# Moving a residual addition from GpSimd into TensorE's PSUM accumulation, in the first block of a four-block transformer kernel

## Chip, cores and metric

## What is computed

The input `x` has 4096 rows (8 x 512 tokens) of 128 float32 numbers. Four blocks follow one another, each with a layer norm ahead of it and a residual around it. Blocks 2 and 4 are a mixture of eight experts, block 3 is an attention. The change touches block 1 alone, which is (shortened):

```
def block1(x, params, w1, b1, w2, b2, gamma1, beta1, gamma2, beta2):
    attn_out = cumprod(cos(x.reshape(B, T, H, dk)), axis=-1).reshape(B, T, C)
    x1 = layer_norm(x + attn_out, gamma1, beta1)
    q = cumprod(cos(x1[..., :16]), axis=-1)
    h = einsum('btq,fq->btf', q, w1) + b1          # 512 wide
    ffn_out = einsum('btf,cf->btc', relu(h), w2) + b2
    return layer_norm(x1 + ffn_out, gamma2, beta2)

x = x + block1(layernorm(x), ...)
```

The layer norm has the form z * gamma + beta, so x1 is `z1 * gamma1 + beta1`, and what block 1 adds to x is `z2 * gamma2 + beta2`.

## The kernel before, in words

A group is 512 tokens, kept as 128 partitions x 4 tiles x 128 columns. There are eight groups, and block 1 works on them in pairs (q = 0 and 1). Each engine has its own program, written out by hand; the engines meet at semaphores. `run_pairs` calls `first_block` five times on every engine: once with the head alone (pair 0, the preamble), three times with head and tail (the head of pair i+1 and the tail of pair i; I call this a round), and once with the tail alone (pair 3). `late` marks the calls that also finish the pair before: layer norm "n" of the new x, its store, its transposes and the router's logits.

The order of one round, on each engine:

- VectorE (DVE): statistics of x (L864, "stats_x") and of the pair before ("stats_n"); then it waits for ScalarE's normalised x (`turns_ready`), rounds it (L900), subtracts (L903), takes the magnitude (L854); waits for ScalarE's cosine; seven products along each head (L915); x + attention (L920, into `sm`); its statistics ("stats_a"). Then the tail: it waits for the FFN (`ffn_psum`), adds the PSUM bank `TB[q]` and `x1b[q]` (L929), and takes "stats_s". Then gamma1 times the normalised `sm` (L882, which gives `x1g_ready`), the angles of the 16 FFN inputs (L940 to L950), the logits (L957), gamma2 times the normalised `x1b` (L882 again, `x2g_ready`), the products of the 16 cosines (L971), and their split into bfloat16 parts (L983 to L996, `qsplit_ready`).
- GpSimd (POOL): for each of the norms x, n, a, s a power (-0.5) of four columns and a product (L493, L494). Then two full-width additions of the tail, `xn = x1b + xb_all` (L510), and two of the head, `x1b = sm + (b2 + beta1)` (L519). `xb_all` is x + beta2, made once in the preamble by eight full-width additions (L527) after the first two of L519.
- ScalarE (ACT): copies the transposed split out of PSUM (L666), `relu(0)` (two of L661), the normalised x of the next pair (L654, eight), `relu(1)`, the cosine (L676), norm n (L654 into `xf`), two copies of x (L680), two copies of transposes (L683), norm a (L654 into `sm`), norm s (L654 into `x1b`), the cosine of the 16 angles (L691).
- TensorE (PE): eight transposes of the split (L1344, after `qsplit_ready`), eight products with w1 into the four banks `F` (L1351), 32 calls with w2 per q pair half by half into `TB[0]` and `TB[1]` (L1334, each float32 call shows as two MATMUL records, 64 records per round), then the transposes and the logits of the pair before (L1320, L1366).

ScalarE runs `relu(0)` ahead of the normalised x, in its program's order:

```
if tail:
    relu(0)
if head:
    normalised("x", 1, yt, ..., turns_ready)
if tail:
    relu(1)
```

Of the kernel before, what the change touches and what calls it, by code (L numbers as in the profile page):

```python
# [20 lines left out]
ALU = mybir.AluOpType  # L21
# [73 lines left out]
def build(nc, x_in, fw1, fb1, fw2, fb2, gamma1, beta1, gamma2, beta2, wq, wk, wv, wo, rf, wr, ew1, ew2, out):  # L95
# [27 lines left out]
    with ExitStack() as ctx:  # L123
# [102 lines left out]
        hi_one = kfeat[1][:].rearrange("p a b c -> p (a b c)").bitcast(BF16)[:, 0:NTS * NHI].rearrange("p (s c) -> p s c", c=NHI)  # L226
        xb_all = kfeat[0][:].rearrange("p a b c -> p (a b c)").rearrange("p (t c) -> p t c", c=C)

        y_all = [kfeat[q][:].rearrange("p t s (i c) -> p (t s i c)", c=C)
# [44 lines left out]
        za_ready, zs_ready, x1g_ready, x2g_ready = sem("za_ready"), sem("zs_ready"), sem("x1g_ready"), sem("x2g_ready")  # L274
        x1b_ready = sem("x1b_ready")
        qangle_ready, qcos_ready, qsplit_ready = sem("qangle_ready"), sem("qcos_ready"), sem("qsplit_ready")
# [54 lines left out]
        ATT_POOL, ATT_DVE = 6, 30  # L331
        A_POOL, A_DVE = 8, 62

# [117 lines left out]
        def _(pool):  # L451
# [8 lines left out]
            g.memset(half_pi[:, :], HALF_PI)  # L460
            g.memset(neg_half[:, :], -0.5)
            for e in range(NE):
                g.memset(first_bonus[:, e, :], float(NE - e))
# [23 lines left out]
            def first_block(i, head, tail, late):  # L487
                def root(k, d):

                    n = norms[k]  # L490
                    for q in range(2):
                        pool.wait_ge(N["var_" + k], nth(i, q, 2 * d))
                        step.after(step.mark(g.tensor_tensor(n["rstd"][q][:, :], n["var"][q][:, :], neg_half[:, :], ALU.pow)))  # L493
                        g.tensor_tensor(n["shift"][q][:, :], n["neg_mean"][q][:, :], n["rstd"][q][:, :], ALU.mult)\  # L494
                            .then_inc(N["rstd_" + k], 1)

                if head:
                    root("x", 1)
                if late:
                    root("n", -1)  # L500
                if head:
                    root("a", 1)
                if tail:
                    root("s", 0)
                    for q in range(2):
                        pool.wait_ge(x2g_ready, nth(i, q))
                        if late:
                            pool.wait_ge(x_kept, nth(i, q, -2))
                            pool.wait_ge(xf_ready, nth(i, q, -2))
                        g.tensor_tensor(xn[q][:, :, :], x1b[q][:, :, :], xb_all[:, pair_tiles(i, 0, q), :], ALU.add).then_inc(xn_ready, 1)  # L510
                if head:
                    if not tail:
                        pool.wait_ge(weights_in, 16 * 14)
                        step.after(step.mark(g.tensor_tensor(gb[:, B2, :], gb[:, B2, :], gb[:, BE1, :], ALU.add)))
                    for q in range(2):
                        pool.wait_ge(x1g_ready, nth(i, q, 2))
                        if tail:
                            pool.wait_ge(xn_ready, nth(i, q))
                        g.tensor_tensor(x1b[q][:, :, :], sm[q][:, :, :], gb[:, B2, :].unsqueeze(1).broadcast_to([P, GT, C]),  # L519
                                        ALU.add).then_inc(x1b_ready, 1)  # L520
                if head and not tail:
                    pool.wait_ge(x_loaded[0], 32)
                    pool.wait_ge(x_loaded[1], 16 * (NG - 2))
                    toks = []
                    for b in range(NG):
                        t = slice(b * GT, (b + 1) * GT)
                        toks.append(step.mark(g.tensor_tensor(xb_all[:, t, :], x_all[:, t, :],  # L527
                                                              gb[:, BE2, :].unsqueeze(1).broadcast_to([P, GT, C]), ALU.add)))
                    step.after(toks[-1])

            run_pairs(pool, first_block, step, A_POOL)
# [110 lines left out]
        def _(act):  # L642
# [3 lines left out]
            def first_block(i, head, tail, late):  # L646
# [39 lines left out]
                if tail:  # L686
                    normalised("s", 0, x1b, lambda q, t: x1b[q][:, t:t + 1, :], zs_ready)
                if head:
# [101 lines left out]
        def _(dve):  # L790
# [66 lines left out]
            def first_block(i, head, tail, late):  # L857
# [39 lines left out]
                if head:  # L897
# [18 lines left out]
                    for q in range(2):  # L916
                        if tail:
                            dve.wait_ge(x1b_ready, nth(i, q))
                        step.after(tok[q])
# [5 lines left out]
                if tail:  # L925
                    for q in range(2):
                        dve.wait_ge(ffn_psum, nth(i, q))
                        dve.wait_ge(x1b_ready, nth(i, q))
                        tok[q] = MARK(v.tensor_tensor(x1b[q][:, :, :].rearrange("p a b -> p (a b)"), TB[q][:, :],  # L929
                                                      x1b[q][:, :, :].rearrange("p a b -> p (a b)"), ALU.add))  # L930
                    for q in range(2):
                        step.after(tok[q])
                    ln_stats("s", lambda q, t: x1b[q][:, t, :])
                if head:
                    times_gamma(za_ready, 1, sm, sm, G1, x1g_ready)

                    qy = [q_rest[q][:, 0, :, :] for q in range(2)]
                    for q in range(2):
                        dve.wait_ge(x1g_ready, nth(i, q, 2))
                        tok[q] = MARK(v.tensor_tensor(qy[q], sm[q][:, :, 0:NQ],  # L940
                                                      gb[:, BE1, 0:NQ].unsqueeze(1).broadcast_to([P, GT, NQ]), ALU.add))
# [17 lines left out]
                if tail:  # L959
                    times_gamma(zs_ready, 0, x1b, x1b, G2, x2g_ready)  # L960
                if head:
                    for q in range(2):
# [333 lines left out]
        def _(pe):  # L1296
# [31 lines left out]

            def add_half(dst, half, hidden, w):

                for t in range(GT):
                    for c in (2 * half, 2 * half + 1):
                        ins = mm(dst[:, t * P:(t + 1) * P], hidden(c, t), w(c), start=(t == 0 and c == 0),  # L1334
                                 stop=(t == GT - 1 and c == 3))
                return ins

            def first_block(i, head, tail, late):
                if tail:  # L1340
                    for q in range(2):
                        pe.wait_ge(qsplit_ready, nth(i, q))
                        for t in range(GT):
                            ins = tr(TA[q][:, :].bitcast(BF16)[:, t * P:(t + 1) * P], q_split[q][:, t, :], identb[:, :])  # L1344
                        ins.then_inc(qt_psum, 1)
                    for q in range(2):
                        pe.wait_ge(qt_ready, nth(i, q))
# [6 lines left out]
                    for q in range(2):  # L1354
                        for half in range(2):
                            pe.wait_ge(h_ready, i * 4 + (2 * q + half + 1))
                            ins = add_half(TB[q], half, lambda c, t: hid[q][:, c, t * P:(t + 1) * P], lambda c: w2t[:, c, :])
                        ins.then_inc(ffn_psum, 1)
# [207 lines left out]
```

## Time and profile before

| what | us |
|---|---|
| device time, median of 3 runs (819.29, 820.81, 821.03) | 820.81 |
| span of the profiled execution, first to last instruction | 819.4 |
| TensorE busy in that span | 508.3 |
| VectorE busy | 472.3 |
| GpSimd busy | 391.0 |
| ScalarE busy | 349.3 |

The profiled execution has no time of its own beside its span; the span is 1.4 us below the median of the runs. Block 1 ends with its last logits at about 185.5 us of the span. A row of the timeline reads: start, duration, engine, line, operation, output<-input, partitions x elements, how many in a row, and in brackets the idle time ahead with what ended it.

### The profile page before, as it was taken

How to read it: one execution, taken by the hardware profiler on the slowest of the kernel's cores; microseconds unless marked ns; L12 is line 12 of the kernel's file. 1: busy time of each engine (PE TensorE's matmuls, PEld its weight loads, DVE VectorE, ACT ScalarE, POOL GpSimd, SP SyncE). 2: the span in 40 equal slices, each digit the busy share in tenths (PEclk: the TensorE clock that was granted, in tenths of full speed). 3: DMA queues.
4: the chain of work that ended last, by engine and by line, in shares of the span. 5: the costliest groups of instructions: out<-in, count | busy, mean ns of one | idle time of the engine just before them, and what ended most of it. 6: DMA issues, size and time to landing. Idle time of an engine off the chain costs nothing.

```text
span 819.4 us, 10932 instructions
## 1 busy us (share of the span) xinstructions
PE 508.3 (62%) x3482; PEld 397.7 (49%) x3485; DVE 472.3 (58%) x1440; ACT 349.3 (43%) x559; POOL 391.0 (48%) x449
## 2 busy tenths in 40 slices
PE   1061725630579999617889888886234877777730
PEld 1031615520369999514466555453123766666630
DVE  4758888438823434228999999982593222222217
ACT  3143658451123434217788879772120222222212
POOL 3714364333365555175455455210055677777733
PEclk9996757655579999957999999997555999999985
DMA  7000000000024343310011101000001222222129
GB/s 198 0 0 1 26 0 26 26 26 1 6 58 127 104 128 104 95 48 23 21 36 40 29 23 38 14 14 13 13 1 32 68 77 77 77 77 80 53 71 262
DMA packets 55333, 43.31 MB, mean 53 GB/s; under 512 B 6904, under 2 KB 49024, under 8 KB 55296
## 3 DMA queue, kind: packets, MB, share of 16 engines
q1 hardware_dynamic: 47104, 26.06, 11.4%
q0 software_dynamic: 8192, 16.79, 7.2%
q8 instruction: 18, 0.29, 0.2%
q14 instruction: 19, 0.16, 0.1%
HBM read 28.15 MB, written 14.68 MB: 52 GB/s over the span
## 4 chain that ended last, share of the span: by engine, by line
PE 30%; DVE 19%; POOL 18%; issue 17%; ACT 9%; DMA 4%; SPq 2%; POOLq 0%; DVEq 0%; ACTq 0%
PE TB L1334 11%; POOL pair L537 5%; POOL y_dram L544 4%; POOL y_in L588 4%; PE TB L1388 3%; PE F L1325 2%; PE F L1327 2%; PE F L1326 2%; DMA pair<-xf_dram,gather_idx 2%; DVE kfeat L1052 2%; PE TA L1320 2%; ACT pair L654 2%; SPq L440 1%; PE F L1453 1%; PE TA L1501 1%
## 5 line engine op out<-in xcount | busy, mean ns | idle before, releaser
L707 ACT ACTIVATE hid<-F 128x1024 f32<-128x1024 f32 x64 | 65.6, 1025 | 224.9 <-PE F L1327 224.9
L537 POOL DMA_INDIRECT pair<-xf_dram,gather_idx x128 | 122.7, 959 | 63.0 <-issue 32.3
L1334 PE MATMUL TB<-ew,hid 128*128 128x128 f32 x1024 | 128.6, 288 | 0.0
L1334 PEld LDWEIGHTS TB<-ew,hid 128*128 128x128 f32 x1024 | 126.6, 205 | 0.4 <-ACT hid L707 0.4
L849 DVE CAST xt_part<-TA 128x512 fp32r<-128x512 f32 x32 | 22.1, 692 | 130.3 <-PE TA L1320 130.3
L544 POOL DMA_INDIRECT y_dram<-pair,scatter_idx x64 | 62.6, 978 | 28.7 <-issue 18.6
L588 POOL DMA_INDIRECT y_in<-y_dram,y_idx x64 | 64.6, 1009 | 22.9 <-issue 16.5
L1325 PE MATMUL F<-xt_part,ew_part 128*128 128x512 f32 x128 | 55.0, 429 | 3.0 <-DVE xt_part L850 3.0
L1320 PE MATMUL TA<-ident,pair 128*128 128x128 f32 x128 | 23.4, 313 | 50.5 <-DMA pair<-xf_dram,gather_idx 50.5
L1327 PE MATMUL F<-xt_part,ew_part 128*128 128x512 f32 x128 | 51.9, 406 | 0.0
L1326 PE MATMUL F<-xt_part,ew_part 128*128 128x512 f32 x128 | 51.6, 403 | 0.0
L1320 PEld LDWEIGHTS TA<-ident,pair 128*128 128x128 f32 x128 | 16.9, 157 | 58.7 <-DMA pair<-xf_dram,gather_idx 38.0
L1172 DVE TENSOR_SCALAR pair<-F 128x1024 f32<-128x1024 f32 x32 | 38.9, 1215 | 9.9 <-PE F L1453 8.3
L595 POOL TENSOR_TENSOR rstd_a<-var_a,neg_half 128x4 f32<-128x4 f32 x8 | 8.3, 1031 | 75.9 <-DVE var_a L1159 75.9
L1084 DVE COPY pair<-TB 128x512 f32<-128x512 f32 x32 | 22.0, 688 | 31.0 <-PE TB L1334 31.0
L1388 PE MATMUL TB<-qfeat,kfeat 128*128 128x128 bf16 x128 | 21.3, 288 | 28.9 <-DVE kfeat L1056 28.9
L549 POOL TENSOR_TENSOR qfeat<-kfeat,iota_lo 128x1024 bf16<-128x1024 bf16 x8 | 20.7, 2612 | 38.8 <-DVE kfeat L1052 38.8
L1178 DVE TENSOR_TENSOR pair<-F,pair 128x1024 f32<-128x1024 f32 x32 | 38.8, 1212 | 0.4
L1501 PE MATMUL TA<-kfeat,pair 128*32 128x256 f32 x512 | 31.3, 399 | 10.9 <-ACT kfeat L742 9.4
L1344 PE MATMUL TA<-identb,q_split_mem 128*128 128x128 bf16 x32 | 4.1, 310 | 50.3 <-DVE q_split_mem L996 48.9
L1334 PEld LDWEIGHTS TB<-w2t,hid 128*128 128x128 f32 x256 | 32.5, 208 | 1.5 <-issue 1.1
L1334 PE MATMUL TB<-w2t,hid 128*128 128x128 f32 x256 | 31.9, 290 | 0.0
(276 smaller groups left out, 1249.1 us busy)
## 6 DMA issues: line engine op xcount, KB each, us to landing
ew<-in_L_ffn_W SPq DMA_DIRECT2D x32, 256.0 KB, 3.4
xf_dram<-xf SPq DMA_DIRECT2D x16, 256.0 KB, 2.3
y_dram<-pair SPq DMA_DIRECT2D x16, 256.0 KB, 2.5
kfeat<-y_dram SPq DMA_DIRECT2D x16, 256.0 KB, 5.1
x_all<-in_L_attn_a_x SPq DMA_DIRECT2D x8, 256.0 KB, 4.9
pair<-xf_dram,gather_idx POOLq DMA_INDIRECT x128, 2.5
out_dram<-x_all SPq DMA_DIRECT2D x8, 256.0 KB, 4.2
y_in<-y_dram,y_idx POOLq DMA_INDIRECT x64, 2.6
```

The lines of the kernel that those rows point to most:

```text
L537: g.indirect_dma_start(gathered[s][:, t, :], None, xf_dram[:, :], bass.IndirectOffsetOnAxis(gather_idx[s][:, t:t + 1], 0))\
L544: g.indirect_dma_start(y_dram[:, :], bass.IndirectOffsetOnAxis(scatter_idx[s][:, t:t + 1], 0), expert_out[s][:, t, :], None).then_inc(scat ...
L588: g.indirect_dma_start(y_in[b.q][:, s, t, :], None, y_dram[:, :], bass.IndirectOffsetOnAxis(y_idx[b.q][:, s, t:t + 1], 0)).then_inc(y_gath ...
L707: a(hid[s][:, 2 * half:2 * half + 2, :], F[:, 2 * half:2 * half + 2, :], ACT.Gelu).then_inc(eh_ready, 1)
L1172: return MARK(v.tensor_scalar(dst, src, ROUND, ROUND, ALU.add, ALU.subtract))
L1320: ins = tr(dst[:, t * P:(t + 1) * P], src(t), ident[:, :])
L1325: mm(dst, w[0], x[0], start=True, stop=False)
L1326: mm(dst, w[1], x[0], start=False, stop=False)
L1327: return mm(dst, w[0], x[1], start=False, stop=True)
L1334: ins = mm(dst[:, t * P:(t + 1) * P], hidden(c, t), w(c), start=(t == 0 and c == 0), stop=(t == GT - 1 and c == 3))
L1388: ins = mm(TB[1][:, 0:2 * NHI], lo_hot[:, s, :], hi_hot[:, s, :, :].rearrange("p k c -> p (k c)"), start=(s == 0), stop=(s == NTS - 1))
L1501: ins = mm(H_A[j * VW:(j + 1) * VW, a * 2 * P:(a + 1) * 2 * P].rearrange("p (s c) -> p s c", s=2), vk[b.q][:, a, t, j * VW:(j + 1) * VW], ...
```

## The change

In the tail TensorE first puts two terms into the bank `TB[q]`: an identity matmul of `zg`, which is gamma1 times the normalised row sum (x1 without its beta1), and a matmul of a row of ones with the row b2 + beta1. Both are float32, 512 columns wide. The products with w2 then accumulate onto them. So `x1b = sm + row` on GpSimd (L519) and `x1b = TB + x1b` on VectorE (L929) go; the statistics "s" and norm s read `TB` itself. `xn = x1b + xb_all` (L510) moves from GpSimd to VectorE, between gamma2 and L971. `zg` has memory of its own, so that it lives until the next round's TensorE reads it.

```
@@ gpsimd @@
-                    for q in range(2):
-                        pool.wait_ge(x2g_ready, nth(i, q))
-                        ...
-                        g.tensor_tensor(xn[q], x1b[q], xb_all[..], ALU.add).then_inc(xn_ready, 1)
-                if head:
-                    ...
-                    for q in range(2):
-                        pool.wait_ge(x1g_ready, nth(i, q, 2))
-                        ...
-                        g.tensor_tensor(x1b[q], sm[q], gb[:, B2, :] broadcast, ALU.add).then_inc(x1b_ready, 1)
                 if head and not tail:
+                    pool.wait_ge(weights_in, 16 * 14)
+                    g.tensor_tensor(gb[:, B2, :], gb[:, B2, :], gb[:, BE1, :], ALU.add).then_inc(row_ready, 1)
...
@@ scalar @@
-                    normalised("s", 0, x1b, lambda q, t: x1b[q][:, t:t + 1, :], zs_ready)
+                    normalised("s", 0, x1b, lambda q, t: TB[q][:, t * P:(t + 1) * P].unsqueeze(1), zs_ready)
@@ vector @@
-                        dve.wait_ge(x1b_ready, nth(i, q))
-                        tok[q] = MARK(v.tensor_tensor(x1b[q], TB[q][:, :], x1b[q], ALU.add))
-                    ln_stats("s", lambda q, t: x1b[q][:, t, :])
-                    times_gamma(za_ready, 1, sm, sm, G1, x1g_ready)
+                    ln_stats("s", lambda q, t: TB[q][:, t * P:(t + 1) * P])
+                    times_gamma(za_ready, 1, zg, sm, G1, x1g_ready)
...
                     times_gamma(zs_ready, 0, x1b, x1b, G2, x2g_ready)
+                    for q in range(2):
+                        dve.wait_ge(x2g_ready, nth(i, q))
+                        ...
+                        v.tensor_tensor(xn[q], x1b[q], xb_all[:, pair_tiles(i, 0, q), :], ALU.add).then_inc(xn_ready, 1)
@@ tensor @@
+            def residual(i, q, late):
+                if late:
+                    pe.wait_ge(zs_ready, nth(i, q, -2))
+                pe.wait_ge(x1g_ready, nth(i, q))
+                mm(TB[q][:, :], ident[:, :], zg[q].rearrange("p t c -> p (t c)"), start=True, stop=False)
+                mm(TB[q][:, :], ones_f, gb[0:1, B2, :].unsqueeze(1).broadcast_to([1, GT, C]), start=False, stop=False)
 
                         ins.then_inc(qt_psum, 1)
+                    for q in range(2):
+                        if q == 0 and not late:
+                            pe.wait_ge(row_ready, 1)
+                        residual(i, q, late)
                     for q in range(2):
                         pe.wait_ge(qt_ready, nth(i, q))
...
-                            ins = add_half(TB[q], half, ...)
+                            ins = add_half(TB[q], half, ..., onto=True)
```

## Rows read from the trace of the kernel before

**Rows 1.** The page's granted clock in 40 slices, tenths of full speed.

```profile
PEclk9996757655579999957999999997555999999985
```

**Rows 2.** Windows, third round and last tail: length, PE PEld DVE ACT POOL busy, clock, DMA.

```profile
117.00:149.60 32.60, 16.19 (x104) 13.16 (x106) 27.79 (x139) 21.26 (x46) 15.22 (x20) 0.66 0.05 16
149.60:185.50 35.90, 21.01 (x127) 17.41 (x128) 11.12 (x69) 19.80 (x39) 9.63 (x14) 0.64 0.10 30
```

**Rows 3.** Timeline of the third round's start, TensorE, ScalarE and VectorE.

```profile
116.97 1.03 PE L1344 MATMUL TA<-identb,q_split_mem 128*128 128x128 bf16 x8 [15.26 <-DVE q_split_mem L996]
...
118.67 1.49 PE L1351 MATMUL F<-q_t_mem,w1k 128*128 128x512 bf16 x3 [0.66 <-ACT q_t_mem L666]
...
119.34 1.94 ACT L661 ACTIVATE hid<-F 128x1024 f32<-128x1024 f32 x2 [0.64 <-PE F L1351]
...
121.26 3.18 ACT L654 ACTIVATE pair<-x_all,shift_x,rstd_x 128x128 f32 x8
...
122.16 7.50 PE L1334 MATMUL TB<-w2t,hid 128*128 128x128 f32 x64
...
122.94 0.43 DVE L900 TENSOR_SCALAR pair<-pair 128x512 f32<-128x512 f32 x1 [0.64 <-ACT pair L654]
```

**Rows 4.** Timeline of the same round's end, VectorE, GpSimd and ScalarE.

```profile
134.22 1.28 DVE L929 TENSOR_TENSOR pair<-TB,pair 128x512 f32<-128x512 f32 x2
...
135.56 3.18 ACT L654 ACTIVATE sm<-sm,shift_a,rstd_a 128x128 f32<-128x128 f32 x8 [2.66 <-POOL shift_a L494]
...
138.78 0.69 DVE L882 TENSOR_TENSOR sm<-sm,gb 128x512 f32<-128x512 f32 x1 [0.18 <-ACT sm L654]
...
139.83 3.18 ACT L654 ACTIVATE pair<-pair,shift_s,rstd_s 128x128 f32<-128x128 f32 x8 [1.09 <-POOL shift_s L494]
...
143.05 1.15 DVE L882 TENSOR_TENSOR pair<-pair,gb 128x512 f32<-128x512 f32 x1 [0.84 <-ACT pair L654]
144.12 4.12 DVE L971 TENSOR_TENSOR qc<-qc 128x32 f32<-128x32 f32 x8
144.39 1.26 POOL L510 TENSOR_TENSOR xn<-pair,kfeat 128x512 f32<-128x512 f32 x1 [0.74 <-DVE pair L882]
```

**Rows 5.** Chain of waits from 143 to 150 us: start, us, engine, tile, line.

```profile
144.12 0.29 DVE qc L971 x2
...
144.61 1.01 issue
```

**Rows 6.** TensorE's timeline in the preamble, its only float32 products 512 wide.

```profile
46.35 2.07 PE L1314 MATMUL TA<-rf_block,hid 128*128 128x512 f32 x2 [28.73 <-DVE rf_block L840]
48.22 1.91 PE L1315 MATMUL TA<-rf_block,hid 128*128 128x512 f32 x2
```

**Rows 7.** Windows of TensorE alone in the third round: length, busy, clock, DMA.

```profile
118.00:122.50 4.50, 3.57 (x10) 0.50 0.00 0
122.50:130.00 7.50, 7.50 (x68) 1.00 0.00 0
```

**Rows 8.** Timeline of the last tail, TensorE, VectorE and GpSimd.

```profile
154.75 8.24 PE L1334 MATMUL TB<-w2t,hid 128*128 128x128 f32 x64
...
163.03 0.69 DVE L929 TENSOR_TENSOR pair<-TB,pair 128x512 f32<-128x512 f32 x1 [2.88 <-PE TB L1334]
...
170.74 1.04 DVE L882 TENSOR_TENSOR pair<-pair,gb 128x512 f32<-128x512 f32 x1 [0.84 <-ACT pair L654]
171.86 1.26 POOL L510 TENSOR_TENSOR xn<-pair,kfeat 128x512 f32<-128x512 f32 x1 [0.63 <-DVE pair L882]
```

**Rows 9.** Timeline of the preamble, VectorE beside GpSimd.

```profile
27.00 0.45 POOL L514 TENSOR_TENSOR gb<-gb 128x128 f32<-128x128 f32 x1
...
29.07 1.11 DVE L882 TENSOR_TENSOR sm<-sm,gb 128x512 f32<-128x512 f32 x1 [0.85 <-ACT sm L654]
...
31.54 9.90 POOL L527 TENSOR_TENSOR kfeat<-x_all,gb 128x512 f32<-128x512 f32 x8
...
38.32 3.72 DVE L971 TENSOR_TENSOR qc<-qc 128x32 f32<-128x32 f32 x8 [0.49 <-ACT qc L691]
```

More of the change, by code:

```diff
@@ L227, in build @@
         xb_all = kfeat[0][:].rearrange("p a b c -> p (a b c)").rearrange("p (t c) -> p t c", c=C)
+        zg = [qfeat[1][:, 0, q, :].rearrange("p (t c) -> p t c", t=GT) for q in range(2)]
+        ones_f = qfeat[1][0:1, 1, 0, 0:P]
         y_all = [kfeat[q][:].rearrange("p t s (i c) -> p (t s i c)", c=C)
@@ L274, in build @@
         za_ready, zs_ready, x1g_ready, x2g_ready = sem("za_ready"), sem("zs_ready"), sem("x1g_ready"), sem("x2g_ready")
-        x1b_ready = sem("x1b_ready")
+        row_ready = sem("row_ready")
         qangle_ready, qcos_ready, qsplit_ready = sem("qangle_ready"), sem("qcos_ready"), sem("qsplit_ready")
@@ L331, in build @@
         ATT_POOL, ATT_DVE = 6, 30
-        A_POOL, A_DVE = 8, 62
+        A_POOL, A_DVE = 8, 60
         def run_pairs(eng, work, steps=None, marks=0):
@@ L461, in _ @@
             g.memset(neg_half[:, :], -0.5)
+            g.memset(ones_f, 1.0)
             for e in range(NE):
@@ L504, in first_block @@
                     root("s", 0)
-                    for q in range(2):
-                        pool.wait_ge(x2g_ready, nth(i, q))
[L507 to L510, printed above, removed]
-                if head:
-                    if not tail:
-                        pool.wait_ge(weights_in, 16 * 14)
-                        step.after(step.mark(g.tensor_tensor(gb[:, B2, :], gb[:, B2, :], gb[:, BE1, :], ALU.add)))
-                    for q in range(2):
-                        pool.wait_ge(x1g_ready, nth(i, q, 2))
[L517 to L520, printed above, removed]
                 if head and not tail:
+                    pool.wait_ge(weights_in, 16 * 14)
+                    g.tensor_tensor(gb[:, B2, :], gb[:, B2, :], gb[:, BE1, :], ALU.add).then_inc(row_ready, 1)
                     pool.wait_ge(x_loaded[0], 32)
@@ L529, in first_block @@
                     step.after(toks[-1])
+                    pool.sem_inc(row_ready, 1)
             run_pairs(pool, first_block, step, A_POOL)
@@ L916, in first_block @@
                     for q in range(2):
-                        if tail:
-                            dve.wait_ge(x1b_ready, nth(i, q))
                         step.after(tok[q])
@@ L927, in first_block @@
                         dve.wait_ge(ffn_psum, nth(i, q))
[L928 to L932, printed above, removed]
-                    ln_stats("s", lambda q, t: x1b[q][:, t, :])
+                    ln_stats("s", lambda q, t: TB[q][:, t * P:(t + 1) * P])
                 if head:
-                    times_gamma(za_ready, 1, sm, sm, G1, x1g_ready)
+                    times_gamma(za_ready, 1, zg, sm, G1, x1g_ready)
                     qy = [q_rest[q][:, 0, :, :] for q in range(2)]
@@ L960, in first_block @@
                     times_gamma(zs_ready, 0, x1b, x1b, G2, x2g_ready)
+                    for q in range(2):
+                        dve.wait_ge(x2g_ready, nth(i, q))
+                        if late:
+                            dve.wait_ge(x_kept, nth(i, q, -2))
+                            dve.wait_ge(xf_ready, nth(i, q, -2))
+                        elif q == 0:
+                            dve.wait_ge(row_ready, 2)
+                        v.tensor_tensor(xn[q][:, :, :], x1b[q][:, :, :], xb_all[:, pair_tiles(i, 0, q), :], ALU.add).then_inc(xn_ready, 1)
                 if head:
@@ L1327, in product, with add_half @@
                 return mm(dst, w[0], x[1], start=False, stop=True)
-            def add_half(dst, half, hidden, w):
+            def add_half(dst, half, hidden, w, onto=False):
                 for t in range(GT):
                     for c in (2 * half, 2 * half + 1):
-                        ins = mm(dst[:, t * P:(t + 1) * P], hidden(c, t), w(c), start=(t == 0 and c == 0),
+                        ins = mm(dst[:, t * P:(t + 1) * P], hidden(c, t), w(c), start=(t == 0 and c == 0 and not onto),
                                  stop=(t == GT - 1 and c == 3))
                 return ins
+            def residual(i, q, late):
+                if late:
+                    pe.wait_ge(zs_ready, nth(i, q, -2))
+                pe.wait_ge(x1g_ready, nth(i, q))
+                mm(TB[q][:, :], ident[:, :], zg[q].rearrange("p t c -> p (t c)"), start=True, stop=False)
+                mm(TB[q][:, :], ones_f, gb[0:1, B2, :].unsqueeze(1).broadcast_to([1, GT, C]), start=False, stop=False)
             def first_block(i, head, tail, late):
@@ L1356, in first_block @@
                             pe.wait_ge(h_ready, i * 4 + (2 * q + half + 1))
-                            ins = add_half(TB[q], half, lambda c, t: hid[q][:, c, t * P:(t + 1) * P], lambda c: w2t[:, c, :])
+                            ins = add_half(TB[q], half, lambda c, t: hid[q][:, c, t * P:(t + 1) * P], lambda c: w2t[:, c, :],
+                                           onto=True)
                         ins.then_inc(ffn_psum, 1)
```

2 lines of the change are left out of this document (1 added, 1 removed).

## The prediction

> **What bounds the kernel.** I read the page first, then windows by stage, then the timeline of block 1 with all engines, and the chain of waits where the timeline left a question. The change touches only block 1, so what counts is the time from 0 to about 185.5 us; nothing behind it changes its work. The windows cut block 1 into a preamble, three rounds much alike, of which the third lasts 32.6 us, and a last tail of 35.9 us [rows 2]. In a round VectorE is busy 27.79 of 32.60 us, more than any other engine, and GpSimd 15.22 [rows 2]. So a round is VectorE's program plus the places where it waits. There are two kinds of these.
>
> The first is the start of the round. TensorE transposes the split at 116.97; ScalarE's relu(0) starts at 119.34, which is 2.37 us later; the normalised x follows behind relu(0), at 121.26; VectorE's L900 starts at 122.94 after 0.64 us idle for it [rows 3]. TensorE, ScalarE and VectorE form one chain there, without slack: what makes relu(0) late makes L900 late by as much.
>
> The second is the end of the round. Eight tiny products L971 take 4.12 us, while GpSimd runs its full-width additions L510 and L519 [rows 4]. The chain of waits shows two of the products in 0.29 us, and then a gap of 1.01 us that it can only call issue [rows 5]. The gap ends at 145.62, where GpSimd's L510, 1.26 us from 144.39, ends [rows 4]. The products are not slow; they are kept out until a GpSimd addition is done.
>
> **What the change gives.** (a) L971 without GpSimd beside it: eight at 0.29 / 2 = 0.145 us is 1.16 us, against 4.12 to its last end: 3.0 us saved [rows 4, 5].
>
> (b) L929, 1.28 us of VectorE [rows 4], goes. In a round I value it at nothing on the gamma1 path: the second L882 there already waited 0.18 us for ScalarE's norm a, which runs from 135.56 for 3.18 us and depends on stats_a, not on L929 [rows 4]. VectorE will simply wait 1.28 us more there. On the gamma2 path it is worth something: norm s started at 139.83 after waiting 1.09 us for GpSimd; with statistics 1.28 us earlier it can start when norm a ends, at 138.74, so 1.09 us earlier [rows 4].
>
> (c) L510's work on VectorE: two additions of 128x512 float32. The nearest rows are L882, 0.69 us alone, 0.60 from start to start, so 1.25 us for both. In exchange the second L882 loses its wait (1.15 against 0.69, some 0.47 us up to the start of L971) [rows 4]. L971 then starts at 143.05 - 1.09 + 0.60 + 1.25 = 143.81 instead of 144.12, 0.3 us earlier. Statistics and norm s now read PSUM instead of SBUF; I cost that at nothing, since the L929 row with a PSUM operand (0.64 each) is no longer than L882's.
>
> Gain of a round: 3.0 + 0.3 = 3.3 us.
>
> **What it costs.** (d) Four float32 matmuls of 512 columns stand on TensorE between the transposes and L1351, where TensorE used to wait about 0.3 us for ScalarE's copy. Nothing covers them: L1351 feeds relu(0). The only such calls in block 1's trace are L1314 and L1315, one call each, shown as two records each. From 46.35 to 50.13 they take 1.9 us a call [rows 6]. The page shows full clock there [rows 1], but I read this as a clock that was not recorded yet: in the third round, at 0.50 [rows 7], three L1351 (bfloat16, 512 columns) take 1.49 us to the last one's end [rows 3], and a float32 call of 1.9 us is some four of them. The other bound is the full clock: 64 records of 128 columns in 7.50 us are 0.117 us each [rows 3], so a call of 512 columns (two records, four times as wide) is 0.94 us. The row of ones has one partition, but as many columns; I take it at the full price, as no row shows a cheap narrow one.
>
> So four calls cost between 3.75 us (full clock) and 7.6 us (half). Which? In the third round the clock was 0.50 until 122.5 and 1.00 after [rows 7], 5.5 us after the first transpose, and TensorE was idle for 0.9 of the 4.5 us before it rose. I take the same moment, 5.6 us: the calls start at 1.05 us, run 4.55 us at half clock (2.4 calls), and the other 1.6 calls take 1.5 us: R = 6.1 us. Then the first two of L1351 and the start of relu(0) take 0.65 us at full clock (1.1 at half). relu(0) starts 1.05 + 6.1 + 0.65 = 7.8 us after the first transpose instead of 2.37: D = 5.4 us late. ScalarE holds behind relu(0) the normalised x, relu(1), the cosine and norm n; VectorE stands at L900. The FFN's 64 records move too, but they ended some 4 us before L929 wanted them in a round, and D shifts both.
>
> (e) The last tail has no head to wait for, but here the FFN itself is the path. The 64 records start at 154.75, 5.2 us after the first transpose (149.6 in rows 2, the end of the third round), last 8.24, and VectorE waits 2.88 us for the last of them [rows 8]. Now relu(0) ends at 7.8 + 1.94 = 9.75, the last L1351 at 10.2, and 64 records at full clock last 7.3: 17.5 instead of 13.45, +4.0. Statistics start right there instead of after L929 (-0.8), and behind norm s the second L882 at 170.74, its wait gone, and two additions on VectorE end 0.5 us before GpSimd's L510 did at 173.12 [rows 8]. Net +2.7 us.
>
> (f) Preamble: GpSimd's two L519 go, so the eight L527 (9.90 us from 31.54) start when L514 is done, near 27.5, and end near 37.4, before L971 starts at 38.32. L971 took 3.72 us there, so against 1.16 there are 2.5 us to be had. Against that, gamma1's L882 and the angle steps now meet L527 from the start; L882 at 29.07 took 1.11 beside an addition [rows 9]. I take -1.5 us, bounds -3 and +1.
>
> The Trainium skill ("SBUF — State Buffer", section "SBUF: two separate sides") says that whichever of VectorE and GpSimd starts first holds the shared pair for the whole instruction and the other is fully blocked. Here it speaks against the change: L882 would be blocked by up to one L527 of 1.24 us twice, as an estimate, and the preamble would gain nothing (+9.0 in all). The 1.11 us of L882 agrees with the blocking.
>
> **Sum.** 3 x (D - 3.3) + (D - 2.7) - 1.5 = 4 D - 14.1. With D = 5.4: +7.5 us. The span would be 819.4 + 7.5 = 826.9, the median 820.81 + 7.5 = 828.3 us. A shift of 0.2% (1.6 us) is about what a measurement can tell.
>
> **Rivals.**
> - The clock stays at half through all four calls: R = 7.6, D = 7.4, +15.5 us, 836. For it: the clock is 0.50 at the round's start, and L1314 and L1315 ran 3.8 us without a pause and none at double pace [rows 6]. Against it: 5.5 us after the first transpose the clock was 1.00 [rows 7].
> - Faster: the clock is already full, or rises right behind the transposes. R = 3.75, D = 3.1, -1.7 us, 819. It decides once the four calls take under 4.2 us (D = 3.5). For it: VectorE's gain is sure. Against it: 0.50 in rows 7.
> - A draw: R between 3.8 and 4.6 (or a cheap row of ones, two calls in place of four at little cost): within 1.6 us, 821.
> - The change doesn't free L971: then its 4.12 us stay, +3.0 in each round, 837. Rows 5 speak against it: the gaps end with GpSimd's instructions.
>
> **Numbers.** Forecast 0.66 (its own range 823.5 to 832), half clock throughout 0.12, no relief for L971 0.03, draw 0.09, faster 0.10. Slower by over 0.2%: 0.66 + 0.12 + 0.03 = 0.81; same 0.09; faster 0.10. The range leaves out about one in ten at either side: 820.5 to 834.
>
> **What would show it.** Right: in a round, relu(0) over 7 us after the first L1344, an idle time of some 6 us ahead of L900, eight L971 in some 1.3 us, rounds of 34 to 35 us, no L929, and in the last tail the FFN ending 17 us or so after the first transpose. Wrong: calls of about 1 us each, L900 not waiting, or L971 still 4 us long. A longer wait of norm s or a slower reading of PSUM would add to the time by a path that I cost at nothing.

## The result, and the profile after

The changed kernel takes 831.34 us (median of 4 runs, 830.33 to 833.97) against 820.92 us for the kernel before: a ratio of 1.0128, 95% interval 1.0106 to 1.0151. It is 10.4 us slower; the forecast was 7.5 us slower, 828.3 us, and the range of 820.5 to 834.0 holds the time. The span of the profiled execution is 830.5 us, 11.1 over the one before.

Line numbers shift with every kernel. In the changed one L1343 are the transposes (L1344 before), L1334 and L1335 the new identity and row calls, L1354 the first layer (L1351), L1325 the second (L1334), L651 relu (L661), L890 the rounding (L900), L872 the products with gamma (L882), L951 the moved addition, L962 the eight small products (L971), L516 the eight additions of the preamble (L527).

Windows of the changed kernel, cut at the first transposes of each stage: the three rounds. The columns are those of [rows 2].

```profile
49.90:81.60 31.70, 15.26 (x88) 9.83 (x88) 21.16 (x116) 15.67 (x34) 7.34 (x12) 0.74 0.00 1
81.60:117.70 36.10, 23.70 (x112) 14.52 (x112) 24.08 (x140) 20.76 (x46) 9.65 (x16) 0.64 0.05 16
117.70:153.80 36.10, 22.82 (x112) 13.54 (x113) 24.10 (x139) 20.74 (x46) 9.67 (x16) 0.69 0.05 15
```

The third round lasts 36.1 us instead of 32.6 [rows 2]. VectorE's busy time fell from 27.79 to 24.10 us, TensorE's rose from 16.19 to 22.82. The first round, at 31.7 us, is no longer like the others. The timeline of the third round's start, to be held against [rows 3]:

```profile
117.75 1.03 PE L1343 MATMUL TA<-identb,q_split_mem 128*128 128x128 bf16 x8 [11.08 <-DVE q_split_mem L987]
...
118.57 2.02 PE L1334 MATMUL TB<-qfeat,ident 128*128 128x512 f32 x2
...
120.52 2.07 PE L1335 MATMUL TB<-gb,qfeat 1*128 1x512 f32 x2
...
122.52 2.08 PE L1334 MATMUL TB<-qfeat,ident 128*128 128x512 f32 x2
...
124.53 2.07 PE L1335 MATMUL TB<-gb,qfeat 1*128 1x512 f32 x2
...
127.60 1.94 ACT L651 ACTIVATE hid<-F 128x1024 f32<-128x1024 f32 x2 [8.13 <-PE F L1354]
...
131.10 0.43 DVE L890 TENSOR_SCALAR pair<-pair 128x512 f32<-128x512 f32 x1 [8.02 <-ACT pair L644]
```

relu(0) starts 9.85 us after the first transpose, where it was 2.37. VectorE stands 8.02 us ahead of L890, where it stood 0.64. The windows of TensorE alone say which clock it had:

```profile
117.70:130.10 12.40, 12.09 (x24) 0.50 0.00 0
130.10:137.50 7.40, 7.40 (x66) 1.00 0.00 0
```

TensorE was busy for 12.09 of 12.40 us and the clock stayed at its low level (1.2 GHz) for all of it. Before, with 3.57 of 4.50 us busy, it rose at 122.5, 5.5 us after the first transpose [rows 7]. In the first round it was already at the high level, after the two wide products of the preamble:

```profile
50.40 1.08 PE L1334 MATMUL TB<-qfeat,ident 128*128 128x512 f32 x2
51.41 1.12 PE L1335 MATMUL TB<-gb,qfeat 1*128 1x512 f32 x2
...
55.24 1.94 ACT L651 ACTIVATE hid<-F 128x1024 f32<-128x1024 f32 x2 [3.77 <-PE F L1354]
```

There relu(0) is 5.3 us after the first transpose (49.95). The end of the third round, against [rows 4]:

```profile
146.79 2.86 ACT L644 ACTIVATE pair<-TB,shift_s,rstd_s 128x128 f32<-128x128 f32 x8
146.92 0.69 DVE L872 TENSOR_TENSOR qfeat<-sm,gb 128x512 f32<-128x512 f32 x1 [0.84 <-ACT sm L644]
...
150.30 1.29 DVE L951 TENSOR_TENSOR xn<-pair,kfeat 128x512 f32<-128x512 f32 x2
151.50 0.97 DVE L962 TENSOR_TENSOR qc<-qc 128x32 f32<-128x32 f32 x8
...
153.80 1.04 PE L1343 MATMUL TA<-identb,q_split_mem 128*128 128x128 bf16 x8 [11.23 <-DVE q_split_mem L987]
```

The products take 0.97 instead of 4.12 us, and there is no gap between them. From relu(0) to the next first transpose it is 26.2 us instead of 30.2: the gain is 4.0 us a round. The last tail, against [rows 8], and the preamble, against [rows 9]:

```profile
166.49 7.87 PE L1325 MATMUL TB<-w2t,hid 128*128 128x128 f32 x64
...
174.47 1.68 DVE L854 BATCH_NORM_STATS2 stats_s<-TB 128x6 f32<-128x128 f32 x8 [18.09 <-PE TB L1325]
...
183.15 1.64 DVE L854 BATCH_NORM_STATS2 stats_n<-xn 128x6 f32<-128x128 f32 x8
```

```profile
27.90 10.69 POOL L516 TENSOR_TENSOR kfeat<-x_all,gb 128x512 f32<-128x512 f32 x8
28.02 3.36 DVE L872 TENSOR_TENSOR qfeat<-sm,gb 128x512 f32<-128x512 f32 x2 [2.93 <-ACT sm L644]
...
39.74 0.97 DVE L962 TENSOR_TENSOR qc<-qc 128x32 f32<-128x32 f32 x8 [0.61 <-ACT qc L681]
...
49.95 0.62 PE L1343 MATMUL TA<-identb,q_split_mem 128*128 128x128 bf16 x8 [1.38 <-DVE wkf L835]
```

Summed: preamble -1.6 us, first round -1.1, second and third +3.5 each, last tail (first transpose to the last logits, 36.0 before and 41.6 after) +5.6. That is +9.9 of the 11.1 us of the spans. The other 1.2 us lie behind block 1 (635.1 against 633.9 us), where the program is the same; their cause is open.

### The profile page after: what moved, and what is told of

Read it like the earlier page. It is cut to its first block, busy times and chain, and to the rows that moved or that the text cites. A ratio compares the mean times of both kernels' runs of the same rounds, so it can differ in the third digit from the quotient of the medians.

```text
span 830.5 us, 10971 instructions
## 1 busy us (share of the span) xinstructions
PE 532.6 (64%) x3517; PEld 402.0 (48%) x3517; DVE 459.0 (55%) x1440; ACT 347.7 (42%) x559; POOL 371.5 (45%) x434
## 4 chain that ended last, share of the span: by engine, by line
PE 29%; DVE 21%; issue 18%; POOL 18%; ACT 8%; DMA 3%; SPq 2%; DVEq 0%; POOLq 0%; ACTq 0%
PE TB L1325 10%; POOL y_dram L534 5%; POOL pair L527 5%; POOL y_in L578 4%; PE TB L1392 2%; PE F L1316 2%; PE F L1318 2%; PE F L1317 2%; DVE kfeat L1043 2%; PE TA L1311 2%; PE F L1457 1%; ACT sm L644 1%; SPq L442 1%; DVE pair L1169 1%; DMA pair<-xf_dram,gather_idx 1%
## 5 line engine op out<-in xcount | busy, mean ns | idle before, releaser
L527 POOL DMA_INDIRECT pair<-xf_dram,gather_idx x128 | 122.7, 959 | 63.5 <-issue 32.9
L1325 PE MATMUL TB<-ew,hid 128*128 128x128 f32 x1024 | 127.7, 286 | 0.0
L1325 PEld LDWEIGHTS TB<-ew,hid 128*128 128x128 f32 x1024 | 125.7, 204 | 0.4 <-ACT hid L697 0.4
L1311 PEld LDWEIGHTS TA<-ident,pair 128*128 128x128 f32 x128 | 17.5, 162 | 59.7 <-DMA pair<-xf_dram,gather_idx 38.8
L1163 DVE TENSOR_SCALAR pair<-F 128x1024 f32<-128x1024 f32 x32 | 38.8, 1213 | 11.1 <-PE F L1457 9.6
L585 POOL TENSOR_TENSOR rstd_a<-var_a,neg_half 128x4 f32<-128x4 f32 x8 | 8.3, 1031 | 78.4 <-DVE var_a L1150 78.4
L539 POOL TENSOR_TENSOR qfeat<-kfeat,iota_lo 128x1024 bf16<-128x1024 bf16 x8 | 20.7, 2610 | 38.7 <-DVE kfeat L1043 38.7
L496 POOL TENSOR_TENSOR rstd_a<-var_a,neg_half 128x4 f32<-128x4 f32 x8 | 8.1, 1014 | 64.3 <-DVE var_a L865 64.3
L1457 PE MATMUL F<-ew_part,xt_part 128*128 128x512 f32 x96 | 28.6, 437 | 5.8 <-ACT xt_part L708 5.8
L1325 PEld LDWEIGHTS TB<-w2t,hid 128*128 128x128 f32 x256 | 31.2, 202 | 1.4 <-issue 1.1
```

Source lines behind the costliest of these rows:

```text
L527: g.indirect_dma_start(gathered[s][:, t, :], None, xf_dram[:, :], bass.IndirectOffsetOnAxis(gather_idx[s][:, t:t + 1], 0))\
L1163: return MARK(v.tensor_scalar(dst, src, ROUND, ROUND, ALU.add, ALU.subtract))
L1311: ins = tr(dst[:, t * P:(t + 1) * P], src(t), ident[:, :])
```

## The experiments

The question was no longer whether the calls cost time, but why the clock didn't rise in 12 us of work, and what the change would be worth if the calls were covered. Of the four calls of a round, two have 128 partitions (identity) and two have one (the row). The "first transpose to relu(0)" of the four stages is the number to compare: 5.3, 9.9, 9.9, 9.9 us in the changed kernel.

### e1_no_row: the identity calls alone

```
-  mm(TB[q][:, :], ones_f, gb[0:1, B2, :] broadcast, start=False, stop=False)
```

> Leaves out the row b2 + beta1 (the two matmuls of one partition), so each round has two float32 calls of 512 columns ahead of L1354 instead of four. In the changed kernel four calls took 8.0 us at the low clock, and each microsecond of relu(0) being late went into the round. Theory (the calls cost their own time, nothing covers them): two calls cost 3.9 us, relu(0) starts 6.1 us after the first transpose instead of 9.85, and the kernel takes about 14 us less than the changed one, 817. Beside it: if the one-partition calls are also what kept the clock low, the clock rises during or right behind the two identity calls and another 1 to 2 us go per round, 813. Rival (a wait for PSUM or for the semaphores costs, not the columns): the time stays within 3 us of the changed kernel.

Measured: 813.27 us, ratio to before 0.9895 (0.9876 to 0.9914). The row is worth 18 us, more than the 14 that were expected for its two calls' own time. A window of TensorE in its third round, which starts at 111.39:

```profile
114.00:116.00 2.00, 2.00 (x7) 0.86 0.00 0
```

The clock rose while the second identity call ran, some 3 us after the first transpose. Stages: 4.3, 4.3, 4.4, 4.5 us.

### e2_row_full: a row call as high as the array

```
-  ones_f = qfeat[1][0:1, 1, 0, 0:P]          # 1 partition, 1.0
+  ones_f = qfeat[1][:, 1, 0, 0:P]            # 128 partitions, 1/128
-  gb[0:1, B2, :] ... [1, GT, C]
+  gb[:, B2, :]   ... [P, GT, C]
```

> The same four calls, but the row is made with all 128 partitions (a stationary 1/128 in each, times the row that every partition holds), so columns and records are unchanged. Theory A (the calls of one partition kept the clock at the low level): the clock rises while the calls run, the last calls take 1 us instead of 2, relu(0) starts about 7 to 8 us after the first transpose in the rounds 2 and 3 and in the last tail, and the kernel takes 5 to 8 us less than the changed one, 824 to 826. Theory B (the clock does not care how many partitions a call has): 0.50 for over 10 us behind the first transpose as in the changed kernel, and its time within 1.5 us of it.

Measured: 820.62 us, ratio 0.9991 (0.9973 to 1.0009), that is the kernel before, and 10.7 us under the changed one. The timeline and windows of its third round:

```profile
117.75 2.02 PE L1334 MATMUL TB<-qfeat,ident 128*128 128x512 f32 x2
...
119.57 1.91 PE L1335 MATMUL TB<-gb,qfeat 128*128 128x512 f32 x2
...
121.28 1.84 PE L1334 MATMUL TB<-qfeat,ident 128*128 128x512 f32 x2
...
122.95 1.02 PE L1335 MATMUL TB<-gb,qfeat 128*128 128x512 f32 x2
123.81 1.03 PE L1354 MATMUL F<-q_t_mem,w1k 128*128 128x512 bf16 x4
...
124.44 1.94 ACT L651 ACTIVATE hid<-F 128x1024 f32<-128x1024 f32 x2 [5.78 <-PE F L1354]
```

```profile
118.00:122.50 4.50, 4.50 (x6) 0.50 0.00 0
122.50:124.40 1.90, 1.90 (x6) 0.89 0.00 0
```

The last call takes 1.02 us, and relu(0) starts 7.5 us after the first transpose (116.93). The stages are 6.5, 7.1, 7.5 and 6.0 us. Two things are in the difference. The clock rises under these calls. And at the low clock a row call takes 2.00 us from its start to the next call's in the changed kernel (120.52 to 122.52), and 1.71 here (119.57 to 121.28). That is not a price of the one partition alone: the second identity call of the changed kernel has 128 partitions and stands between two one-partition calls, and it takes 2.01 us too (122.52 to 124.53). The extra 0.3 us comes at each change of height. The weight loads (PEld) show where: the changed kernel's is recorded as its matmul starts (120.52), and the one here 0.85 us ahead of its matmul (119.57):

```profile
120.52 0.50 PEld L1335 LDWEIGHTS TB<-gb,qfeat 1*128 1x128 f32 x2 [1.50 <-issue]
```

```profile
118.72 0.34 PEld L1335 LDWEIGHTS TB<-gb,qfeat 128*128 128x128 f32 x1 [0.52 <-issue]
```

Four calls at the low clock are 8.0 us in the changed kernel (118.57 to 126.53), and would be 6.95 at the pace of this one (1.82 for the first, three of 1.71). So some 1.0 of the 2.3 us between 9.85 and 7.5 is the change of height; the rest is the clock.

### e3_no_calls: the gain by itself

```
-  residual(i, q, late)                       # for q = 0, 1
-  onto=True
+  onto=False
```

> Leaves out all four calls, so x1 and the row are missing from the result; VectorE's and GpSimd's side is that of the changed kernel. It measures the gain by itself. Theory: preamble -1.6, three rounds of 28.6 us (4.0 less than before in each), last tail about 2 us less than before: 820.9 - 15.5 = 805.5. Rival (the gain is smaller, as VectorE waits elsewhere once relu(0) is on time): 810 or more.

Measured: 804.96 us, ratio 0.9808 (0.9788 to 0.9828). Theory met. From relu(0) of the third round to the next first transpose it is 26.25 us, as in the changed kernel:

```profile
109.32 1.94 ACT L651 ACTIVATE hid<-F 128x1024 f32<-128x1024 f32 x2 [0.71 <-PE F L1353]
...
135.57 1.03 PE L1343 MATMUL TA<-identb,q_split_mem 128*128 128x128 bf16 x8 [10.38 <-DVE q_split_mem L987]
```

### e4_before_calls: the cost by itself

```
+  mm(TB[q][:, :], ident[:, :], w2t as [P, 512], start=True, stop=False)
+  mm(TB[q][:, :], ident[0:1, :], w2t[0:1] as [1, 512], start=False, stop=True)
```

> The kernel before, with four calls of the same shapes (two of 128 partitions, two of one) in the same place, whose result is overwritten. It measures the cost by itself. Theory: relu(0) starts 9.9 us after the first transpose (5.3 in the first round), and rounds, last tail and sum grow by 2.9 + 7.5 + 7.5 + 7.5 = 25 us: 846. Rival (VectorE's queue before had other waits that cover part of it): under 838.

Measured: 847.42 us, ratio 1.0322 (1.0305 to 1.0339): +25.7 us, none of it covered. Gain (-16.8, from e3) and cost (+25.7) add up to +9.0; the change itself gave +10.4. In the profiled execution the four delays of relu(0), 3.0, 4.5, 7.5 and 7.5 us, make 22.4 of the 23.5 us by which the span grew. In its second round relu(0) came 6.9 us after the first transpose, so the clock rose there even with one-partition rows; in the third it came at 9.9:

```profile
135.11 1.94 ACT L661 ACTIVATE hid<-F 128x1024 f32<-128x1024 f32 x2 [8.13 <-PE F L1356]
```

### e5_early: three calls into TensorE's idle time

```
 if tail:
+    residual(i, 0, late); row(0); residual(i, 1, late)     # residual: identity call with its waits
     transposes                                             # wait for qsplit_ready
-    residual(i, q, late)                                   # for q = 0, 1, with the rows
...
+    row(1)                                                 # between the FFN of q = 0 and of q = 1
```

> The changed kernel with three of the four calls (identity and row of q = 0, identity of q = 1) moved ahead of the eight transposes, where TensorE stood idle for 11 us, and the row of q = 1 between the two halves of the FFN. Nothing is left out. Theory (the calls cost only because nothing covers them where they stood): relu(0) starts 2.4 us after the first transpose again, rounds of 28.7 us as without any call, and only the row of q = 1 shows in the last tail: 805 to 809. Rival (norm s frees the bank too late, so the calls push the transposes back): up to 2 us per round more, 812 to 815.

Measured: 812.41 us, ratio 0.9905 (0.9881 to 0.9929): the rival's figure. What held it up is seen in the second round:

```profile
106.91 2.07 PE L1334 MATMUL TB<-qfeat,ident 128*128 128x512 f32 x2 [5.50 <-ACT pair L644]
...
112.78 1.06 PE L1350 MATMUL TA<-identb,q_split_mem 128*128 128x128 bf16 x8
```

The calls wait for norm s (which reads the bank) until 106.91, run 5.9 us at the low clock, and the transposes follow without a pause, 0.4 to 0.5 us later than the split would allow; in the first round, where the calls start only behind the preamble's wide products, the transposes begin at 54.76 instead of 49.95.

### e6_behind: the calls between the FFN's layers

```
 first layer (L1354)
+residual(i, q, late)                         # for q = 0, 1
 second layer (L1325)
```

> The changed kernel with the four calls behind L1354 and ahead of the FFN's second layer. relu(0) is on time again, but the second layer starts 8 us later. In a round of the kernel before, the FFN ended some 4.5 us before VectorE asked for it. Theory: about 3.5 us of the 8 are left in each round, all of them in the last tail: rounds of 32 us, 820 to 823. Rival (any place behind the transposes is covered in a round): 813.

Measured: 815.63 us, ratio 0.9929 (0.9905 to 0.9953), between the two theories. relu(0) is on time, and VectorE then waits for the FFN, about 2 us a round; its third round shows

```profile
131.78 1.69 DVE L854 BATCH_NORM_STATS2 stats_s<-TB 128x6 f32<-128x128 f32 x8 [1.94 <-PE TB L1325]
```

The calls took 5 us there (117.71 to 122.71) and not 8: the first identity call took 1.84 us, and the other three about 1.05 each, as the clock rose at about 119.6. But it did not stay up. TensorE's windows under these three calls, behind them, and from the second rise on, and then the second layer:

```profile
119.30:122.90 3.60, 3.60 (x8) 0.96 0.00 0
123.00:126.20 3.20, 3.20 (x17) 0.50 0.05 15
126.30:131.70 5.40, 5.40 (x50) 0.99 0.26 83
```

```profile
122.71 9.04 PE L1325 MATMUL TB<-w2t,hid 128*128 128x128 f32 x64
```

TensorE was busy for 3.60 of 3.60 us, with a one-partition call, an identity call and a one-partition call, and right behind them, at about 123.0, the clock fell to 0.50; so it did in each of the four stages. The second layer, all of it 128 partitions high, ran on at the low clock to about 126.4 and took 9.04 us instead of 7.50 [rows 3], which is most of the 1.94 us that VectorE waits. So the clock did not only stay low under such calls; here it was also lost behind them.

### e7_xn_pool: the additions xn back on GpSimd

```
@@ vector @@
-  v.tensor_tensor(xn[q], x1b[q], xb_all[..], ALU.add)
@@ gpsimd @@
+  g.tensor_tensor(xn[q], x1b[q], xb_all[..], ALU.add)
```

> The changed kernel with the two additions xn back on GpSimd (1.26 us each), the two L519 still gone. Theory (L962, the eight products, is kept out by whatever full-width addition GpSimd runs): the products start 1.2 us earlier but last about 2.5 to 3.5 us instead of 0.96, as the second xn addition runs in front of them; 0.3 to 1.5 us more per round, 832 to 836. Rival (only the products' own time counts, or the gain came from L519 alone): 828 or less, as VectorE is relieved of 1.3 us per round.

Measured: 829.18 us, ratio 1.0099 (1.0063 to 1.0135). The total is below what the theory gave; the place is as it said. GpSimd and VectorE in the third round:

```profile
146.00 2.87 POOL L513 TENSOR_TENSOR xn<-pair,kfeat 128x512 f32<-128x512 f32 x2 [2.23 <-DVE pair L878]
146.39 3.08 DVE L960 TENSOR_TENSOR qc<-qc 128x32 f32<-128x32 f32 x8
```

The products take 3.08 us again, and relu(0) to the next first transpose is 27.1 us instead of 26.2: moving xn to VectorE is worth 0.9 us a round, and what else is in the change (L519 and L929 gone, norm s from PSUM; no run parts these) the other 3.1 of the 4.0. In the profiled execution the span is 3.0 us under the changed kernel's: relu(0) came at 6.9 us in the second and third round (9.9 in the last tail), which is 6.0 us less in all, and the three rounds give back 2.7. It is the same clock that moved in e4.

### e8_early_full: e5's places with e2's row

```
 e5_early's order of calls
-  ones_f = qfeat[1][0:1, 1, 0, 0:P]          # 1 partition, 1.0
+  ones_f = qfeat[1][:, 1, 0, 0:P]            # 128 partitions, 1/128
```

> The third placement of this list (three calls ahead of the transposes, the last row inside the FFN) together with the row made by all 128 partitions. Nothing is left out. If full-height calls bring the clock up, TensorE enters the transposes and L1354 at the high clock: relu(0) starts 1.7 to 2.0 us after the first transpose, and the last tail's FFN runs at the high clock too: 1 to 3 us less than the same placement with one-partition rows, 803 to 806. If the clock falls again or does not matter here: the same within 1.5 us.

Measured: 810.04 us, ratio 0.9851 (0.982 to 0.9882): 2.4 us under e5_early (the two intervals just touch), over the 803 to 806 that were expected; the last tail, which is the FFN's own path, ran wholly at the high clock, but the first round's transposes still began at 54.93.

### e9_again: the changed kernel once more

No edit.

> The changed kernel once more, unchanged, beside the next two on one chip, since the rounds of other kernels with one-partition rows fell apart into late ones (9.9 us to relu(0)) and less late ones (6.9). Theory: 829 to 833, with two or three of the four stages at 9.9 us. If the low clock was an accident of one execution: under 826.

Measured: 831.86 us, ratio 1.0130 (1.0102 to 1.0158). Its stages are 5.3, 9.9, 6.8 and 9.9 us. So the low clock is no accident of one execution, but not certain in each stage either.

### e10_row_zeros: full height, ones in one row only

```
-  g.memset(ones_f, 1.0 / P)
+  g.memset(ones_f, 0.0); g.memset(its first partition, 1.0)
```

> The four calls with full-height rows, but the stationary matrix holds ones in its first row and zeros in the other 127: columns, partitions and records as with 1/128 everywhere, but nearly all products are zero. Nothing is left out. Theory A (the clock follows how much of the array an instruction occupies): as with 1/128, 819 to 823, relu(0) 6 to 7.5 us after the first transpose. Theory B (it follows how many products are not zero): as the changed kernel, 829 to 833, 9.9 us in most stages.

Measured: 820.78 us, ratio 0.9996 (0.9978 to 1.0015), stages of 6.1, 6.9, 7.4 and 6.0 us: the same as with 1/128. The third round:

```profile
119.95 1.72 PE L1335 MATMUL TB<-qfeat,ident 128*128 128x512 f32 x2
...
121.51 1.02 PE L1336 MATMUL TB<-gb,qfeat 128*128 128x512 f32 x2
```

So the number of products that differ from zero is not what counts. What counts goes with the height of the row's calls. Two things change together there and no run parts them: the height itself, and the change of height from one call to the next, with its 0.3 us. Against the second speaks only that in the kernel before the clock rose with TensorE idle for 0.9 of 4.5 us [rows 7], so short gaps alone did not hold it down.

### e11_best: the first round's calls too

```
+pe.wait_ge(row_ready, 1)
+for q in range(2):
+    residual(0, q, False); row(q)            # ahead of the wait for rf_block
 pe.wait_ge(setup_dve, 3)
...
-if not late: pe.wait_ge(row_ready, 1)
-residual(i, 0, late); row(0); residual(i, 1, late)
+if late: residual(i, 0, late); row(0); residual(i, 1, late)
```

> The early placement with full-height rows, and the first round's four calls moved further ahead, in front of the wait for rf_block in the preamble, where TensorE stands idle from about 17 to 45 us; zg of the first pair is ready near 32. Nothing is left out. Theory: the 4.6 us by which the calls pushed the first round's transposes back (50.3 to 54.9) go, and the rest stays: 804 to 807. Rival (the calls now hold up L1305 and so the preamble's end): no gain over 810.

Measured: 805.16 us, ratio 0.9802 (0.9786 to 0.9818): 16.2 us faster than before with the whole computation in it, and as fast as e3_no_calls, which has no call at all. Its first and third round:

```profile
29.61 2.05 PE L1308 MATMUL TB<-qfeat,ident 128*128 128x512 f32 x2 [11.75 <-DVE qfeat L872]
...
49.95 0.62 PE L1353 MATMUL TA<-identb,q_split_mem 128*128 128x128 bf16 x8 [1.38 <-DVE wkf L835]
...
106.48 0.95 PE L1353 MATMUL TA<-identb,q_split_mem 128*128 128x128 bf16 x8
...
108.42 1.94 ACT L651 ACTIVATE hid<-F 128x1024 f32<-128x1024 f32 x2 [0.21 <-PE F L1360]
112.44 0.43 DVE L890 TENSOR_SCALAR pair<-pair 128x512 f32<-128x512 f32 x1 [0.63 <-ACT pair L644]
```

The calls run at 29.6, the transposes are back at 49.95, relu(0) starts 1.9 us after the first transpose, and VectorE waits 0.63 us ahead of L890, as before the change. The calls are not free by themselves: relu(0) comes 0.5 us sooner than in e3 (1.94 against 2.44 us), as the clock is up by then, and from there to the next first transpose it is 26.7 us instead of 26.25. In sum nothing is left.

### e12_row_full_again

The edit of e2_row_full, measured again beside e9_again.

> The kernel with full-height rows of 1/128 in the place of the change, again, on one chip with the changed kernel. Theory (the height of the row's calls is worth the difference, not the chip or the hour): 819 to 823 and at least 7 us under the changed kernel of this list. Rival: within 3 us of it.

Measured: 820.94 us, ratio 0.9998 (0.9984 to 1.0012), beside 831.86 for the changed kernel on the same chip. These two kernels differ by 10.9 us, and only in the height of two calls a round.

## Why the prediction held, and where it was off

- **The shape.** "Nothing covers them": shown. The cost alone is +25.7 us (e4), the gain alone -16.8 (e3), and four calls moved into idle time, with rows of full height, cost nothing in sum that can be measured (e11 against e3; in e5, with one-partition rows and the first round's calls behind the preamble's wide products, some 7.5 us stay, 4.7 of them in the first round). The rival "faster" failed because the clock was low, "draw" because the calls lasted longer than 4.6 us in three of four stages.
- **R, the four calls, taken as 6.1 us: the term that was mis-sized.** Measured 8.0 us from the first call's start to the row's end in three stages, and 4.2 in the first round. The low-clock price of a call (1.9) was near (1.95 and 2.00). What failed was "I take the same moment, 5.6 us" for the rise of the clock: it stayed low for over 12 us. D came out as 7.5 in these stages instead of 5.4. That is the rival "half throughout", priced at 7.6 for R and given 0.12; it came true in three stages of four. (Rows 3 shows TensorE idle for 0.66 us ahead of L1351, not "about 0.3"; the sum does not use it.)
- **The total, and the luck in it.** By its own signs the account of the clock missed: the rounds lasted 36.1 us and not 34 to 35, VectorE stood 8.0 us and not some 6, the FFN of the last tail ended 20.7 us after the first transpose and not some 17. Those are signs of "half throughout", whose sum is +15.5 us. Two other terms of the same sum were off the other way: relu(0) of the first round was late by 2.9 us instead of 7.4, and three rounds gained 0.7 us more each. Together they take 6.6 us off. That the total, +10.4, still lies near the forecast of +7.5 is partly luck.
- **"The row of ones ... I take it at the full price."** As columns that was right, and still it is the step that failed: with one-partition rows the clock stays low in most stages, and each of the four calls takes some 0.3 us longer at the change of height. With full-height rows (e2, e12) the stages are 6.0 to 7.5 us in e2, 6.8 in the mean, where the forecast had 7.8, and the kernel comes out within 0.2% of before, at 820.6 and 820.9.
- **The gain of a round, 3.3 us: measured 4.0.** L971 gave 3.2 (0.97 us instead of 4.12). Its start came 0.8 us earlier relative to L900 instead of 0.3: norm s starts 1.2 us earlier instead of 1.09, and reads PSUM in 2.86 us where it read SBUF in 3.18. Nothing was lost by reading PSUM: "stats_s" takes 1.68 us and took 1.65.
- **L929 at nothing on the gamma1 path.** Right: the two L872 of gamma1 now wait 0.46 and 0.84 us for norm a, 1.30 together, where only the second L882 waited, 0.18.
- **The last tail, +2.7: measured +5.6.** The same mis-sized R; behind the FFN it is 1.5 us less (22.5 to 20.9 up to the last logits), near the -0.8 and -0.5 of the forecast. Forecast FFN end 17.5 us after the first transpose, measured 20.7 (174.47 less 153.80).
- **The preamble, -1.5: measured -1.6.** Its two parts: the products at 0.97 us, and the gamma and angle steps slower beside L516. The rule of the Trainium skill ("SBUF — State Buffer", section "SBUF: two separate sides") agrees with the trace as to the blocking, since VectorE's products of two SBUF inputs waited for GpSimd's additions (3.36 us for two L872 beside L516, 0.69 for one in a round). That it would take the whole gain was my estimate and was not so.
- **First round.** I argued that the clock was low in the preamble in spite of the profile's 1.00. L1314 did run at the low level's pace, but in the changed kernel the clock had risen by the time of the first round's calls, which took 1.05 us each. I had counted this round like the others; its relu(0) came 4.6 us sooner than theirs.

Still open: why the clock rose under one-partition rows in some stages and not in others of the same program (e4, e7, e9), whether it is the height or its change between calls, how many partitions are enough, and the 1.2 us behind block 1.

## What to carry to other kernels

Work that is moved onto an idle engine is free only where that engine's queue has idle time at that place: here TensorE was busy 16 of 32.6 us in a round, and yet four calls a stage cost 26 us in the one gap that the next engine was waiting on. With rows of full height they cost nothing in sum where they stood earlier (6 us in the later rounds, 20 in the first) or, one of them, inside the FFN. A gain can be tested apart from its price by leaving the new work out (e3) and by adding it to the old kernel (e4). Where a matmul adds a bias row between other work, try it at the full height of the array, with 1/128 in each partition or ones in one and zeros in the rest: in this kernel that alone gave 10.9 us (e12 against e9).
